# Attention in groups of two sequences with a ring of four, transposing transfers for the outputs, and the copy of outputs between ScalarE's two long operations

## The diff under test

The group becomes two sequences and the ring four slots. A sequence's exponential and what follows come fewer steps after its fills: the values at three steps behind instead of seven, the copy of the outputs at four instead of eight, the projection at six instead of nine. ScalarE's order over the long operations becomes root, root, exponential, exponential, two sequences at a time, and the copy stands between the two long operations of a step. The six transposes of `pack` by TensorE and the two copies of VectorE are replaced by two transposing transfers that the sync engine issues, one step after the normalisation, into a `chunks` of two slots.

```diff
-GROUP = 4
+GROUP = 2
+RING = 4
-    R = 2 * group
-    lag, out, post = R - 1, R, R + 1
+    R = RING
+    lag, out, turned_at, post = R - 1, R, R + 1, R + 2
-        chunks = m.sb("chunks", [P, 3, SEQ], F16)
+        chunks = m.sb("chunks", [P, 2, 3, SEQ], F16)
...
             def split_out(t):
                     pool.wait_ge(att_done, t.times(1, 1))
-                    need(pool, xt_done, t.times(1, 0))
+                    need(pool, chunks_in[(t.c + 1) % 2], At(t.c + 1).use(2, 16 * STEPS))
...
             def step(i):
-                add_bias(i.back(out))
+                add_bias(i.back(turned_at))
                 split_out(i.back(out))
                 norm(i.back(post))
...            # sync engine, after load(t)
+                t = i.back(turned_at)
+                if t.live(NB):
+                    a = t.slot(2)
+                    sp.wait_ge(lo_done, t.times(1, 1))
+                    need(sp, wo_done, t.times(1, -1))
+                    for s in range(STEPS):
+                        sp.dma_start_transpose(out=chunks[:, a, :, s * P:(s + 1) * P], in_=pack[:, s, :]).then_inc(chunks_in[a], 16)
...
-                t = i.back(out - 1)
+                t = i.back(out)          # load of hb
...            # TensorE
             def turn_out(r):
                     pe.wait_ge(o_done, r.times(1, 1))
-                    need(pe, h1_done, r.times(1, 0))
+                    need(pe, att_done, r.times(1, 0))
+                    need(pe, h1_done, r.times(1, -1))
...
-            def turn_pack(r):            # and its call after fill(i, 2)
...
             def project(r):
-                    pe.wait_ge(chunks_done, r.times(2, 2))
-                    pe.wait_ge(att_done, r.times(1, 1))
+                    pe.wait_ge(chunks_in[r.slot(2)], r.use(2, 16 * STEPS, 16 * STEPS))
+                    pe.wait_ge(att_done, min(r.c + 2, NB))
+                    need(pe, h1_done, r.times(1, 0))
...            # VectorE
-            def keep_chunks(r):          # and its call after clamp(i, 2)
...            # ScalarE
             def bulk(i, n):
-                phase = i.slot(R)
-                first = i.back(phase % group)
-                t = first.back(group - 2 * (phase % (group // 2)) - n)
+                period, at = divmod(2 * i.c + n - group - 1, 2 * group)
+                t = At(period * group + at % group)
...
-                if phase % group < group // 2:
+                if at < group:
...
             def step(i):
+                bulk(i, 0)
                 keep_out(i.back(out))
-                bulk(i, 0)
                 bulk(i, 1)
```

More of the change, by code:

```diff
@@ L537, in attention @@
         x_ps = m.ps("x_ps", [P, STEPS, 512], F32)
-        c_ps = [o_ps[:, 3, 0:P].bitcast(F16), o_ps[:, 3, P:SEQ].bitcast(F16), x_ps[:, 0, W:512].bitcast(F16)]
         (dist_mm, clamped, rooted, exped, turned, e10_done, pv_done, o_done, ot_done, recip_done, att_done,
-         hi_done, lo_done, xt_done, chunks_done, wo_done, h1_done, hb_done) = (m.sem(x) for x in (
+         hi_done, lo_done, wo_done, h1_done, hb_done) = (m.sem(x) for x in (
              "dist_mm", "clamped", "rooted", "exped", "turned", "e10_done", "pv_done", "o_done", "ot_done",
-             "recip_done", "att_done", "hi_done", "lo_done", "xt_done", "chunks_done", "wo_done", "h1_done", "hb_done"))
+             "recip_done", "att_done", "hi_done", "lo_done", "wo_done", "h1_done", "hb_done"))
         (stat_done, aggr_done, var_done, rstd_done, xn_done, xhi_done, xlo_done) = (
@@ L545, in attention @@
         padded, halved, set_up = m.sem("padded"), m.sem("halved"), m.sems("set_up", 2)
-        bias_in = m.sem("bias_in")
+        bias_in, chunks_in = m.sem("bias_in"), m.sems("chunks_in", 2)
         stack_in, v_in, hb_in, h1_out, pack_out = (m.sems(x, 2) for x in ("stack_in", "v_in", "hb_in", "h1_out", "pack_out"))
@@ L738, in turn_out @@
                     last.then_inc(ot_done, 1)
-            def turn_pack(r):
[L741 to L748, removed]
             def project(r):
                 if r.live(NB):
-                    pe.wait_ge(chunks_done, r.times(2, 2))
-                    pe.wait_ge(att_done, r.times(1, 1))
+                    pe.wait_ge(chunks_in[r.slot(2)], r.use(2, 16 * STEPS, 16 * STEPS))
+                    pe.wait_ge(att_done, min(r.c + 2, NB))
+                    need(pe, h1_done, r.times(1, 0))
                     for s in range(STEPS):
                         for c, (w, x) in enumerate(CHUNKS):
-                            last = pe.matmul(x_ps[:, s, 0:D], chunks[:, x, s * P:(s + 1) * P], w_out[:, w, :],
+                            last = pe.matmul(x_ps[:, s, 0:D], chunks[:, r.slot(2), x, s * P:(s + 1) * P], w_out[:, w, :],
                                              start=c == 0, stop=c == len(CHUNKS) - 1)
@@ L765, in step @@
                 fill(i, 2)
-                turn_pack(p)
                 fill(i, 3)
@@ L818, in normalise @@
                                             ALU.mult).then_inc(att_done, 1)
-            def keep_chunks(r):
[L821 to L826, removed]
             def add_rows(r):
@@ L855, in step @@
                 clamp(i, 2)
-                keep_chunks(p)
                 clamp(i, 3)
```

## The computation

```python
qkv = x @ W_qkv.T                      # x: 64 sequences of 256 tokens, width 192
qk, v = jnp.split(qkv, 2, axis=-1)
Q = qk.reshape(B, N, H, D).transpose(0, 2, 1, 3)   # 12 heads of 16
V = v.reshape(B, N, H, D).transpose(0, 2, 1, 3)
dist = _l2_dist(Q)                     # sqrt(max(|q|^2 + |k|^2 - 2 q.k, 0))
attn = jax.nn.softmax(-dist * scale, axis=-1)
out = jnp.einsum('bhnm,bhmd->bhnd', attn, V)
out = out.transpose(0, 2, 1, 3).reshape(B, N, E)
return out @ W_out.T + b_out
```

## The kernel as it stood

| | |
|---|---|
| median of 3 runs | 2634.41 us (2634.03 to 2640.91) |
| profiled execution | 2639.26 us |
| its span | 2637.6 us |
| busy PE / DVE / ACT / POOL, whole span | 91% / 75% / 55% / 53% |
| in 500 to 650 us (attention, 150 us): busy PE / DVE / ACT / POOL | 136.57 / 145.82 / 137.61 / 106.98 us |
| granted TensorE clock there | 1.00 |
| DMA share there, rate | 0.68, 162 GB/s |

### One profiled run, no edit

One profiled execution on the slowest core, in us unless ns is written; L12 is line 12 of the kernel. 1 busy time (PEld: TensorE's weight loads), 2 busy tenths in 40 slices (PEclk: granted clock), 3 DMA queues, 4 the chain that ended last, 5 costly groups with the idle time before them and its releaser, 6 DMA issues. The chain is left out here.

```text
span 2637.6 us, 69257 instructions
## 1 busy us (share of the span) xinstructions
PE 2400.3 (91%) x27356; PEld 1964.5 (74%) x27356; DVE 1975.9 (75%) x4293; ACT 1452.1 (55%) x1844; POOL 1398.5 (53%) x1607
## 2 busy tenths in 40 slices
PE   4999589999999866999975999999999999999997
PEld 3777356666666656888854888888888888888886
DVE  7999699999999954788855676766666666666664
ACT  4777499999999943333332444444444444444442
POOL 6887137777777780111123555555555555555553
PEclk9999699999999998999987999999999999999999
DMA  5776567666766527233333555554555555544542
GB/s 143 215 216 206 124 141 170 158 170 158 170 158 170 138 92 240 70 88 94 83 96 85 102 103 103 102 103 89 85 100 106 100 104 101 104 91 80 101 73 33
DMA packets 358884, 320.77 MB, mean 122 GB/s; under 512 B 159008, under 2 KB 331424, under 8 KB 358560
## 3 DMA queue, kind: packets, MB, share of 16 engines
q1 hardware_dynamic: 303264, 247.09, 36.7%
q0 software_dynamic: 55296, 69.25, 16.3%
HBM read 185.61 MB, written 105.38 MB: 110 GB/s over the span
## 5 line engine op out<-in xcount | busy, mean ns | idle before, releaser
L958 PE MATMUL experts_gu_ps<-experts_chunks,weights_wgu 128*128 128x256 f16 x6144 | 703.5, 273 | 10.3 <-DMA experts_chunks<-experts_rows 9.0
L958 PEld LDWEIGHTS experts_gu_ps<-experts_chunks,weights_wgu 128*128 128x128 f16 x6144 | 598.8, 98 | 76.6 <-DMA experts_chunks<-experts_rows 9.1
L997 ACT ACTIVATE experts_silu<-experts_gu_ps 128x512 f32<-128x512 f32 x384 | 208.4, 595 | 663.6 <-PE experts_gu_ps L963 663.6
L1631 POOL DMA_INDIRECT out<-experts_y,experts_ids x256 | 408.1, 1594 | 262.0 <-DVE experts_y L1732 203.5
L1011 DVE SCALAR_TENSOR_TENSOR experts_h<-experts_gu_ps,experts_silu 128x512 f32<-128x512 f32 x384 | 247.7, 686 | 373.9 <-PE experts_gu_ps L963 295.0
L1619 POOL DMA_INDIRECT experts_rows<-packs,experts_ids x256 | 251.2, 981 | 321.6 <-DVE experts_ids L1714 255.0
L979 PE MATMUL experts_y_ps<-weights_wd,experts_h_hi 128*128 128x192 f16 x3072 | 396.3, 246 | 0.6 <-DVE experts_h_lo L1018 0.6
L800 DVE TENSOR_SCALAR att_dist<-att_d_ps 128x512 f32<-128x512 f32 x576 | 378.0, 682 | 22.1 <-PE att_d_ps L695 11.6
L979 PE MATMUL experts_y_ps<-weights_wd,experts_h_lo 128*128 128x192 f16 x1536 | 377.7, 246 | 0.0
L1018 DVE TENSOR_TENSOR experts_h_lo<-experts_h,experts_h_hi 128x512 f16<-128x512 f32 x384 | 265.9, 692 | 42.8 <-DVE experts_h_lo L1018 1.0
L979 PEld LDWEIGHTS experts_y_ps<-weights_wd,experts_h_hi 128*128 128x128 f16 x3072 | 269.4, 98 | 18.0 <-issue 14.6
(11 more groups left out here) (219 smaller groups left out, 4534.3 us busy)
## 6 DMA issues: line engine op xcount, KB each, us to landing
att_moving<-stack SPq DMA_DIRECT2D x128, 192.0 KB
att_fixed<-stack SPq DMA_DIRECT2D x256, 96.0 KB
packs<-att_xpack SPq DMA_DIRECT2D x64, 224.0 KB, 3.0
gates_pack<-packs SPq DMA_DIRECT2D x32, 448.0 KB, 4.8
values<-emb_vals SPq DMA_DIRECT2D x64, 204.0 KB, 3.0
att_vals<-values SPq DMA_DIRECT2D x64, 204.0 KB
h<-emb_h SPq DMA_DIRECT2D x64, 192.0 KB
stack<-emb_q_parts SPq DMA_DIRECT2D x64, 192.0 KB
```

The costliest lines, as they stand in the source:

```text
L958: pe.matmul(self.gu_ps[v][:, half, j, :], w[v][j][:, s, cols], chunks[v][:, x, tokens], start=j == 0 and c == 0, stop=False, skip_group_ch ...
L997: self.nc.scalar.activation(self.silu[:, u % 2], self.gu_ps[u % 2][:, :, 0, :], ACT.Silu, scale=1.0 / SPLIT).then_inc(self.silu_done, 1)
L1631: nc.gpsimd.indirect_dma_start(out=out_dram, in_=y[:, a, s, :], in_offset=None, compute_op=ALU.add, out_offset=bass.IndirectOffsetOnAxis(a ...
```

## Measured

Slower: a run takes 4.3% more time than it did.

| | before | changed |
|---|---|---|
| median | 2637.66 us (4 runs) | 2750.02 us (2746.96 to 2753.79, 4 runs) |
| ratio, 95% interval | | 1.043, 1.0409 to 1.0452 |
| span of the profiled execution | 2637.6 us | 2752.1 us |
| first and last start of ScalarE's copy of the outputs | 346.9 and 974.8 us | 333.8 and 1083.3 us |

A forecast was written before the change was run, and what follows sets the result against it. It took VectorE to bound the old step, and a loop through ScalarE's late copy the new: 697 us against 628, -26 us of fill, +9 us of drain, about +52 us, so 2686 us (2636 to 2715).

The forecast's parts named there:

- the loop: Attention: in every second step ScalarE's root starts at the last clamp's end, delaying copy and next product; about 11.2 us a step.
- VectorE bounds the step of 10.15 us: Attention step before the change: VectorE is busy nearly all of its 10.15 us, while ScalarE has slack.
- ScalarE's step grows to 10.16 us of work: ScalarE in attention: two long operations of 4.04 us, a copy of 0.80, a table load of 1.28 every step.
- the copy would end at T + 4.9 us: Every second attention step: the output copy ends 4.04 + 0.80 us after T, the last clamp's end; the product waits.
- about 7.7 us would follow from that product to the next T: Attention: first product with the values to the next last clamp's end takes about 7.7 us, as before the change.
- the copy would hold the product in the odd step too: The step after the late one: its copy ends at T + 15.0 and the step at about T + 22.5.
- pair of 22.5 us: Two successive attention steps end near T + 12.5 and about T + 22.5, so a step takes about 11.2 us.
- The sum: Whole kernel: 697 us against 628 between first and last copy, -26 us of fill, +9 us of drain; about +52 us.
- The shorter fill: Start of attention: four steps that only fill, an estimated 6.5 us each, go; -26 us.
- one more step of drain: End of attention: one more step of drain follows the last copy; +9 us.
- The four drain intervals at 9 us: Last four of the 63 intervals between first and last copy, estimated at 9 us each.
- The strongest way to the other side: Attention: TensorE and VectorE catch up, ScalarE's 10.2 us alone bind, time 2622 us; faster had 0.11.

## Afterwards

### Why the prediction was right in its direction and the loop, and wrong in the size

The main cause of the loss is a loop over ScalarE, TensorE and VectorE that the copy's place does not make alone, and the rest of the change does not either. These four kernels show it:

| | copy ahead of both long operations | copy between them |
|---|---|---|
| groups of four, ring of eight, copies by VectorE | 2637.87 us | 2636.17 us |
| groups of two, ring of four, transposing transfers | 2630.10 us | 2750.02 us |

The second row changes three things at once, and no run separates them. That it is the groups of two is read from the trace: with them every second step (an even one here) begins on ScalarE with the root of the sequence whose last clamp has only just ended, after 3.96 us of waiting for it. A copy behind that root ends 4.7 us after the root's start, and the only `o_ps` is free no earlier, so TensorE stands idle for 2.3 us, its fills come late, and with them the clamps that release the next such root. With the copy put back ahead of the root, and nothing else, the kernel took 2630.10 us, which is 120 us less and 0.2% under the kernel before.

**That VectorE bounds the step of 10.15 us** was wrong. It was read from a busy share of 97% (145.8 of 150 us). With its two copies to `chunks` all but removed from the kernel before, VectorE was busy 140.3 of 150 us and the step stayed at 10.15 us; the time was 2635.80 us, no measurable difference. The undisturbed steps of the changed kernel took 10.15 us too. In those TensorE was busy 8.87 us, VectorE 9.43 and ScalarE 6.73, so none of the three was full. TensorE's and VectorE's waits there are short ones for each other (0.80 us for VectorE's copy of the turned exponentials, 0.2 to 0.4 us between fills and clamps). That the order between the two sets the 10.15 us is read from these waits and not tested, and which handshake is the tight one stays open.

**That ScalarE's step grows to 10.16 us of work** was right to 0.15 us: with the copy ahead it was busy 147.99 of 150 us, 10.0 us of each step of 10.15.

**That the copy would end at T + 4.9 us**, with T the end of the last clamp, was right: it ended 4.7 us after the root's start, and the first product with the values began 4.83 us after that start.

**That about 7.7 us would follow from that product to the next T**, as before the change, was the step that failed. It was 9.2 us (573.99 to 583.15). The forecast carried the duration over from a step in which TensorE's longest wait was 0.6 us. Here it rested for 2.3 us, and the granted clock was 0.62 over the next 4.44 us: of its two levels, 2.4 and 1.2 GHz, it kept the upper for 1.0 us and then fell to the lower for about 3.2 us (0.50 from 575.50 to 578.20). Ten products of the projection took 1.81 us instead of 0.99. With TensorE kept at work in that gap by products that nobody uses, the clock stayed at 1.00, the remainder was 7.7 us again, a pair of steps took 22.7 us (without such products 24.15), and the time was 2712.98 us. So the clock cost 37 us, and the wait for the late copy the larger rest: 2712.98 us is still 83 us over the kernel with the copy ahead. The Trainium skill, "TensorE: Matmul & The Clock Gate", section "HAM oscillation — how this bites in real kernels", warns that idle gaps between bursts of products bring the clock down to the lower level in the midst of a kernel; the trace agrees, with 0.62 behind a gap of 2.3 us and 1.00 when the gap was filled. The waits of the page's example are about 3 to 5 us long; here 2.3 us was enough, and the measurement decides.

**That the copy would hold the product in the odd step too**, ending at T + 15.0, was wrong, though the length of that step came out near. The copy ended at T + 14.7 (583.87), but the product began only at 585.56, 2.4 us after the odd step's own T, as in the kernel before. The odd step took its undisturbed 10.15 us; the forecast left 10.0 for it. The forecast's pair of 22.5 us was also rounded down: 15.0 and 7.7 make 22.7, which is what the kernel with the gap filled took (22.72), by a late even step and an undisturbed odd one.

**The sum** was +52 us and +112 us came. The clock's 1.4 us in every second of 59 steps is 42 us of the missing 60 (37 by the medians above). The odd steps took 10.15 us and not the forecast 10.0, 4 us. The shorter fill was to give 26 us; the first copy came only 13.1 us earlier, 13 us more. Most of that is the late copy again: with the copy ahead of both long operations the first one came at 324.6 us, 22.3 us earlier than before the change. The 9 us for one more step of drain came out as 6.0 us. The four drain intervals at 9 us were an estimate that no row stood behind; only the last two were short (6.6 and 7.6 us).

**The strongest way to the other side**, ScalarE's 10.2 us alone binding and a time of 2622 us, comes near the kernel with the copy ahead, which took 2630.10 us. Whether ScalarE bound that one is not shown: its root still waited 0.21 us for a clamp, and the step was the 10.15 us of before. For the change as it was made it did not happen, because nothing can catch up in a loop: each root's start is set by the step that its predecessor delayed.

### What to carry to other kernels

Ask of each long operation on a queue how old its input is when it starts. If it starts the moment its input ends, nothing that another engine waits for may stand behind it; with a step of slack the same order costs nothing. A busy share of 97% doesn't show a bound: take the work away and see, or look for small waits that would grow by what is taken. And when a wait is forecast for TensorE, price what follows it at a lower clock too.

### What the runs showed of the hardware

A gap of 2.3 us in TensorE's work, once in 24 us, was enough for the granted clock to fall: 1.00 in the gap and for 1.0 us behind it, about 0.50 over the next 3.2 us, 0.99 from 578.4 to 583 us. The mean of 150 us fell from 1.00 to 0.92, and with the gap filled it was 1.00 again.

A change of function on ScalarE cost 1.31 us from the end of one long operation to the start of the next (562.69 to 564.00), of which 1.28 us is the load. The Trainium skill, "ScalarE: Activation LUTs", section "What ACT_TABLE_LOAD costs", gives about 1283 ns for the load, which this trace shows exactly, and about 1380 ns more for a drain. Here no such drain shows between the end of one operation and the start of the next, and the measurement decides. Two long operations took 7.98 us without a load between them and 9.41 us with one (558.64 to 568.05): a switch costs 1.4 us in this kernel.

With the 128 transposing transfers, in the kernel with the copy ahead, the DMA share over 350 to 900 us was 0.80 against 0.69 in the kernel before, with steps of the same length, and their issues took 1.22 us each (median) on the sync engine's queue. In the middle of the attention no wait for them shows. In the drain, the last steps, which no longer fill, TensorE did wait for them: in the changed kernel 3.36 and 5.46 us ahead of the last two projections, where the kernel before waited 0.72 us for VectorE's copies.
